# A graph layer on one core: list places by matrix products, flags in bf16 pairs, the leftover rows' work moved into the second stage

## The chip, the cores and the metric

The kernel runs on one core of a Trainium2 chip. The metric is the time of one execution on the device in microseconds. Before the change three runs gave 1202.37 us as their median (1200.91 to 1203.8).

## The reference

`x` has 100,000 nodes of 64 numbers. The list `src`, `dst` holds 25,000 random edges in both directions and a self loop per node, 150,000 entries, sorted by `dst`. What must be computed is

```python
h = jnp.maximum(_layernorm(x, axis=-1), 0.0)
def mlp(x): return jax.nn.relu(x @ W1 + b1) @ W2 + b2
m_ij = mlp(jnp.concatenate([h_i, h_j], axis=-1))     # i = src, j = dst
m_ji = mlp(jnp.concatenate([h_j, h_i], axis=-1))
out = x + h + segment_sum(m_ij, i) + segment_sum(m_ji, j)
```

with W1 of 128 x 128 and W2 of 128 x 64. For a self loop both concatenations are [h, h], which is why the kernel treats loops with the nodes. Each random edge stands in the list twice, once in each direction, and each of its list entries adds the same message once more for its mirror, so one message per entry is made and doubled (`w2d`).

## The kernel before

Nodes are cut into 98 chunks of 1024, a chunk into 8 windows of 128. Each window has 64 slots for edges; entries beyond 64 are the "leftover", dealt over 24 columns (`LCOLS`) of 128 lanes. Semaphores order everything by hand: each engine has its own program text, `then_inc` counts and `wait_ge` waits. In the setup and in some other places every VectorE instruction waits for the one before (`step`, `same`, `left`). `slot_loop` runs the body of a chunk for a range of chunks, so that a second piece of work can stand between two ranges.

**Setup.** VectorE reads the lists (128 x 1172 entries), drops loops (`kept_word`), finds where each window's entries start (`codes`, up to 8 window ends in a lane; `code_at`, the place; `code_win`, the window) and checks that the list is sorted (`falls`). POOL scatters the places into a table `starts` in DRAM with eight indirect DMAs, SP reads it back as `start_at`, and POOL gathers 256 entries for each window (`runs`). VectorE then shifts the kept entries together (L950 to L954, seven rounds), unpacks them, makes for each slot a flag of its rank (`is_rank`) and the neighbours' names (`ids`), deals the leftover (`l_chunk`, `l_first`, `l_local`, from the running ends of all 98 chunks, `chunk_end`), and makes `alone`, which a later check of doubles uses.

**Node stage** (`node_slot`, 98 chunks). VectorE sums, centres, reduces the squares and normalises; ScalarE squares and takes the root; TensorE turns, multiplies by W1 and W2 for the loops; POOL adds. A row of the table `T` gets h and the names of its neighbours. POOL does leftover transfers between chunks. After chunk 83 VectorE and ScalarE normalise the leftover's rows (`norm_left`, six instructions on 24 x 2 x 64 elements and two of ScalarE between them).

**Left groups.** Between the stages TensorE and ScalarE take the leftover rows through the layer in six groups of four columns, each a chain turn, copy, product, relu, product, copy. SP and POOL already load for the next stage meanwhile, and POOL looks up 16 of 24 columns of table words (`fetch_seen`).

**Edge stage** (`edge_slot`, 98 chunks). POOL gathers four columns of 128 table rows per chunk (L688) into one of four buffers (`GB`); before chunk t it waits until chunk t - 4 is out of its buffer. TensorE spreads the own rows with a one-hot (L1414), turns the gathered rows (L1418), multiplies (L1426, L1431) and sums into nodes (L1441). At chunks 12, 20, ... 60 VectorE compares for doubles (`match_lag`), and behind the last of them it joins the leftover's messages (L1264, 23 instructions). At the end POOL adds the 24 leftover columns to `out`, which waits for all stores of `out`.

## Time and profile before

| | |
|---|---|
| median of three runs | 1202.37 us |
| profiled execution | 1200.24 us |
| its span, first to last instruction | 1198.5 us |
| TensorE busy | 878.8 us (73%) |
| VectorE busy | 769.7 us (64%) |
| POOL busy | 736.7 us (61%) |
| ScalarE busy | 532.3 us (44%) |
| granted clock, mean | 0.918 |

Busy shares are means over four very different stretches (setup, node stage, left groups, edge stage), so none of them says which engine sets the time. For that the timeline of each stretch is read: which engine has no gap in it, and what ended the gaps of the others. The granted clock is a share of 2.4 GHz; 0.5 is the level of 1.2 GHz. Spans on POOL are rough.

### The profile page before, as it was taken

Reading aid. Unit: us, or ns where it says so; the run is one execution under the profiler, and the core shown is the slowest. Engines: PE = TensorE matmul, PEld = TensorE weight load, DVE = VectorE, ACT = ScalarE, POOL = GpSimd, SP = SyncE. Lnnn points to the kernel's source line nnn. Section 1 sums busy time; section 2 is a strip of 40 time slices with the busy share of each in tenths; the row PEclk is TensorE's granted clock in tenths of the full one; section 3 lists DMA queues with packets and bytes.
Section 4 is the critical chain, followed back from the end, with each engine's and each line's share of the span. In section 5 each row is a group of like instructions: output and inputs, shape, how many; then the busy total and the mean of one; then the engine's idle time right before and its main releaser. Section 6 shows DMA issues by size and latency. Waiting matters only on the chain.

```text
span 1198.5 us, 27377 instructions
## 1 busy us (share of the span) xinstructions
PE 878.8 (73%) x8658; PEld 513.3 (43%) x8658; DVE 769.7 (64%) x1621; ACT 532.3 (44%) x1111; POOL 736.7 (61%) x725
## 2 busy tenths in 40 slices
PE   0001099999699999689789889889887998888101
PEld 0001044344344444234457656666654666666101
DVE  7399988889898989888105555555556655554201
ACT  0001078687588888568324434334332443343000
POOL 2400058367268888554567777777777777777661
PEclk9999999999899999889659999989999999999555
DMA  8100056566366667445517777777776787776330
GB/s 275 27 0 30 0 190 208 185 200 208 133 202 203 225 220 225 135 150 189 163 36 212 233 212 221 216 220 223 223 223 181 215 240 226 228 218 188 66 19 6
DMA packets 126760, 202.95 MB, mean 169 GB/s; under 512 B 27949, under 2 KB 41104, under 8 KB 126608
## 3 DMA queue, kind: packets, MB, share of 16 engines
q1 hardware_dynamic: 103442, 182.31, 45.7%
q0 software_dynamic: 22368, 19.74, 10.7%
q8 instruction: 31, 0.51, 0.2%
q10 hardware_dynamic: 896, 0.20, 0.1%
q14 instruction: 23, 0.19, 0.1%
HBM read 114.65 MB, written 87.51 MB: 169 GB/s over the span
## 4 chain that ended last, share of the span: by engine, by line
PE 45%; POOL 19%; issue 13%; DVE 12%; DMA 8%; ACT 2%; SPq 0%; DVEq 0%; POOLq 0%; ACTq 0%
POOL shared L688 15%; PE bank_pair L1372 11%; PE bank_pair L1378 8%; DMA shared<-table,idx 5%; PE bank_pair L1349 5%; PE bank_pair L1366 5%; PE bank_pair L1426 3%; POOL out_dram L693 3%; PE bank_pair L1414 2%; PE bank_pair L1359 2%; PE bank_pair L1431 2%; PE bank_pair L1418 2%; DVE shared L954 1%; DVE shared L952 1%; PE bank_pair L1394 1%
## 5 line engine op out<-in xcount | busy, mean ns | idle before, releaser
L688 POOL DMA_INDIRECT shared<-table,idx x392 | 380.0, 969 | 133.3 <-issue 110.1
L643 POOL TENSOR_TENSOR n_xh<-nx,n_row 128x512 f32<-128x512 f32 x98 | 124.9, 1275 | 215.4 <-DVE hot L1138 178.9
L1230 DVE TENSOR_TENSOR shared<-bank_pair,shared 128x256 f32<-128x256 f32 x98 | 41.6, 424 | 189.2 <-ACT shared L849 189.2
L767 ACT ACTIVATE n_hid<-bank_pair,b1c 128x512 f32<-128x512 f32 x196 | 133.8, 684 | 36.3 <-PE bank_pair L1378 36.3
L1372 PE MATMUL bank_pair<-n_hid,w2d 128*64 128x512 f32 x392 | 149.3, 632 | 0.3 <-ACT n_hid L767 0.3
L845 ACT COPY shared<-bank_pair 128x512 f32<-128x512 f32 x98 | 57.5, 586 | 169.8 <-PE bank_pair L1418 165.4
L1414 PE MATMUL bank_pair<-shared 128*64 128x64 f32 x1568 | 117.6, 231 | 12.6 <-DVE shared L1212 7.5
L1378 PE MATMUL bank_pair<-n_hT,w1s 64*128 64x512 f32 x392 | 114.3, 661 | 12.0 <-ACT n_hT L782 12.0
L1414 PEld LDWEIGHTS bank_pair<-shared 128*64 128x64 f32 x1568 | 104.0, 144 | 21.5 <-issue 9.2
L1431 PE MATMUL bank_pair<-shared,w1x 128*128 128x512 f32 x196 | 111.9, 654 | 0.7 <-ACT shared L845 0.7
L1426 PE MATMUL bank_pair<-w2d,shared 128*128 128x64 f32 x784 | 108.9, 282 | 0.0
L1426 PEld LDWEIGHTS bank_pair<-w2d,shared 128*128 128x128 f32 x784 | 95.4, 192 | 12.0 <-issue 0.4
L1349 PE MATMUL bank_pair<-ident,n_row 128*128 128x128 f32 x392 | 66.1, 292 | 46.4 <-DVE n_row L1172 46.4
L1159 DVE TENSOR_REDUCE n_var<-n_sq 128x8 f32<-128x512 f32 x98 | 67.1, 685 | 47.4 <-ACT n_sq L772 47.4
L1349 PEld LDWEIGHTS bank_pair<-ident,n_row 128*128 128x128 f32 x392 | 42.3, 144 | 126.3 <-DVE n_row L1172 92.2
L1418 PE MATMUL bank_pair<-ident,shared 128*64 128x128 f32 x392 | 61.1, 279 | 46.2 <-DMA shared<-table,idx 45.9
L794 ACT ACTIVATE n_mT<-bank_pair,b2dc 128x512 f32<-128x512 f32 x98 | 67.4, 687 | 44.7 <-PE bank_pair L1372 44.7
L1245 DVE TENSOR_TENSOR shared<-bank_pair,shared 128x512 f32<-128x512 f32 x98 | 67.7, 691 | 28.2 <-PE bank_pair L1441 26.2
L1138 DVE TENSOR_TENSOR hot<-dl_slot,node_pairs 128x512 bf16<-128x512 bf16 x196 | 81.6, 416 | 0.0
L1441 PEld LDWEIGHTS bank_pair<-shared,hot 64*128 64x128 bf16 x2352 | 42.3, 97 | 79.0 <-issue 77.4
L1212 DVE TENSOR_SCALAR shared<-shared,node_col 128x512 f32<-128x512 bf16 x98 | 49.4, 505 | 39.0 <-PE bank_pair L1418 32.2
L772 ACT ACTIVATE n_sq<-n_cen 128x512 f32<-128x512 f32 x98 | 60.9, 621 | 27.2 <-DVE n_cen L1149 27.2
(300 smaller groups left out, 1507.5 us busy)
## 6 DMA issues: line engine op xcount, KB each, us to landing
shared<-table SPq DMA_DIRECT2D x99, 288.0 KB, 2.8
table<-n_row SPq DMA_DIRECT2D x98, 288.0 KB, 2.6
out_dram<-shared SPq DMA_DIRECT2D x99, 256.0 KB, 2.1
nx<-in_x_dram SPq DMA_DIRECT2D x98, 256.0 KB, 2.8
out_dram<-n_out SPq DMA_DIRECT2D x98, 256.0 KB, 2.0
shared<-out_dram SPq DMA_DIRECT2D x98, 256.0 KB
shared<-window_dst SPq DMA_DIRECT2D x98, 128.0 KB
shared<-table,idx POOLq DMA_INDIRECT x392
```

Source lines behind the costliest of these rows:

```text
L643: nc.gpsimd.tensor_tensor(n_xh[t % BB][:].rearrange("p (i o) d -> p i (o d)", o=2), nx[t % BB][:].rearrange("p (i o) d -> p i (o d)", o=2) ...
L688: pool.indirect_dma_start(out=rows[t % GB][:, i, :], out_offset=None, in_=T_words, in_offset=bass.IndirectOffsetOnAxis(ap=idx[:, i, t:t + ...
L767: nc.scalar.activation(n_hid[:, half], N_HID[half][:], ACT.Relu, bias=b1c[:]).then_inc(n_hid_set, 1)
L1138: return vec.tensor_tensor(to[:].rearrange("p i (q o) -> p i q o", o=2), dl_slot[:, :, bass.ds(t, 1), :].to_broadcast([P, TILES, P // 2, 2 ...
L1245: vec.tensor_tensor(by_half(e_out[u]), E_SUM[u][:, :, 0:TILES * D].rearrange("p h (i d) -> p h i d", d=D), by_half(e_base[(v + 2) % BB]), ...
L1349: last = turn(N_TURN[:, i * P:(i + 1) * P], n_row[v][:, i, RANKS:RANKS + 2 * D], ident[:])
L1372: last = mm(N_MT[half * D:(half + 1) * D, :], w2d[:], n_hid[:, half], start=True, stop=True)
L1378: mm(N_HID[half][:], w1s[q, :], n_hT[q, :], start=True, stop=True).then_inc(n_hid_made, 1)
L1414: mm(E_CAT[D:P, q], e_node[v][:, g // 2, RANKS + g % 2 * D:RANKS + (g % 2 + 1) * D], e_hotT[u][:, q], start=True, stop=True)
L1418: last = turn(E_CAT[0:D, i * P:(i + 1) * P], rows[v][:, i, RANKS:RANKS + D], ident[:])
L1426: last = mm(to[:, i * D:(i + 1) * D], e_hid[:, i * P:(i + 1) * P], w2d[:], start=False, stop=(i == TILES - 1))
L1431: mm(E_HID, w1x[:], e_cat, start=True, stop=True).then_inc(e_hid_made, 1)
```

## The change

1. The places of the windows no longer pass through DRAM. Each of a lane's eight codes is written as a one-hot over the 98 chunks (`in_chunk`) and a one-hot over the 8 windows of a chunk times its value (`in_rank`); eight accumulating products on TensorE put them at their place, and VectorE writes `start_at` from the result. The two `falls` instructions stand behind that.
2. `rank_slot` and `part_f` are written twice side by side in bf16, so that `is_rank` and `ids` are made from pairs of equal neighbours.
3. The leftover's deal comes from two products over chunks in place of four instructions over 24 x 98 elements.
4. Node chunk 0 is normalised while the lists are gathered.
5. `alone` is made between the stages; SP and POOL wait for it (`ALONE`) before they load for the edge stage.
6. `norm_left` is cut into four parts behind `match_lag` 1 to 4 (chunks 12, 20, 28, 36), its square and root on ScalarE at chunks 24 and 32, the left groups at chunks 44, 52, ... 84 of the edge stage, the join at chunk 92.

```diff
--- before.py
+++ after.py
-        NORM_AT = 84
+        SQUARE_AT = 24
+        ROOT_AT = 32
+        GROUPS_AT = range(44, 92, 8)
+        JOIN_AT = 92
...
@@ SP @@
-            sp.wait_ge(far_set, 1)
-            sp.dma_start(starts[0:1024, :]..., far_start[:]).then_inc(far_set, 16)
...
-            sp.wait_ge(start_put, 16 * 8)
-            sp.dma_start(start_at[0:NCH, :], starts[0:NW, :]...).then_inc(start_in, 16)
...
             sp.wait_ge(dl_stored, 16)
+            sp.wait_ge(equal_steps, ALONE)
@@ POOL @@
-            pool.wait_ge(code_set, 1)
-            pool.wait_ge(far_set, 17)
-            for i in range(8):
-                pool.indirect_dma_start(out=starts[:, :], ..., in_=code_at[:, i:i + 1], in_offset=None).then_inc(start_put, 16)
             pool.wait_ge(runs_set, 1)
...
             pool.wait_ge(table_done, 1)
+            pool.wait_ge(equal_steps, ALONE)
@@ ScalarE @@
+            square_node(0, 0)
+            root_node(0)
...
-                if to is dl_slot:
+                if to in (dl_slot, rank_slot):
                     nc.scalar.copy(to[:].rearrange("p t c o -> p (t c) o"), each(turned, 2)).then_inc(fields_copied, 1)
...
-            for n in range(GROUPS):
-                left_cat(n)
-                left_rest(n)
...
+            slot_loop(act, edge_slot, (4, SQUARE_AT), 4)
+            act.wait_ge(l_centred, 1)
+            nc.scalar.activation(l_x, l_cen, ACT.Square).then_inc(l_squared, 1)
+            slot_loop(act, edge_slot, (SQUARE_AT, ROOT_AT), 4)
+            act.wait_ge(l_var_set, 1)
+            nc.scalar.activation(l_std, l_var, ACT.Sqrt, bias=eps[:], scale=1.0 / D).then_inc(l_std_set, 1)
+            first = ROOT_AT
+            for n, stop in enumerate(GROUPS_AT):
+                slot_loop(act, edge_slot, (first, stop), 4)
+                left_cat(n)
+                left_rest(n)
+                first = stop
@@ VectorE, setup @@
-            step(vec.tensor_tensor(falls, d_raw, d_next, ALU.is_gt))
-            step(vec.tensor_reduce(counts[:, 1:2], falls, AX.X, ALU.add))
...
+            step(vec.tensor_scalar(code_is[:], codes[:], 0.0, None, ALU.is_gt))
+            step(vec.tensor_tensor(code_value[:], code_at[:], code_is[:], ALU.mult))
+            step(vec.tensor_scalar(code_chunk[:], code_win[:], 3, None, ALU.logical_shift_right))
+            step(vec.tensor_scalar(code_rank[:], code_win[:], R - 1, None, ALU.bitwise_and))
+            step(vec.tensor_tensor(in_chunk[:], each(code_chunk[:], NCH), chunk_no[:]..., ALU.is_equal))
+            step(vec.tensor_tensor(in_rank[:], each(code_rank[:], R), eight[:]..., ALU.is_equal))
+            vec.tensor_tensor(in_rank[:], in_rank[:], each(code_value[:], R), ALU.mult).then_inc(code_set, 1)
+            step(vec.tensor_scalar(past_end[:], win_no[:], float(LAST_WIN), float(E), ALU.is_gt, ALU.mult))
+            dve.wait_ge(starts_made, 1)
+            vec.scalar_tensor_tensor(out=start_at[0:NCH, :], in0=bank[5][0:NCH, 0:R], scalar=float(E), in1=past_end[0:NCH, :],
+                                     op0=ALU.min, op1=ALU.max).then_inc(runs_set, 1)
+            step(vec.tensor_tensor(falls, d_raw, d_next, ALU.is_gt))
+            step(vec.tensor_reduce(counts[:, 1:2], falls, AX.X, ALU.add))
...
-            dve.wait_ge(start_in, 16)
-            vec.memset(start_at[0:1, 0:1], 0).then_inc(runs_set, 1)
+            sum_node(0, 0, 0)
+            centre_node(0, 0)
+            dve.wait_ge(n_squared, 1)
+            vec.tensor_reduce(n_var[:], n_sq[:], AX.X, ALU.add).then_inc(n_var_set, 1)
+            dve.wait_ge(n_std_set, 1)
+            vec.reciprocal(n_inv[:], n_std[:]).then_inc(n_inv_set, 1)
+            norm_node(0, 0, 0)
...
+            def in_pairs(a):
+                return a.unsqueeze(2).to_broadcast([P, NT, RANKS // 2, 2])
+            vec.tensor_tensor(is_rank[:].rearrange("p n (h o) -> p n h o", o=2), in_pairs(rank_slot[:]...), ..., ALU.is_equal).then_inc(is_rank_set, 1)
...
+            for part in range(NAME_PARTS):
+                vec.tensor_tensor(ids_of[:, :, part], is_rank[:]..., in_pairs(part_f[:, part]), ALU.mult).then_inc(ids_steps, 1)
...
-            step(vec.tensor_tensor(ended, ends, dealt, ALU.is_le))
-            step(vec.tensor_reduce(l_chunk[:], ended, AX.X, ALU.add))
-            step(vec.tensor_tensor(ended, ends, ended, ALU.mult))
-            step(vec.tensor_reduce(l_first[:], ended, AX.X, ALU.max))
+            dve.wait_ge(ends_dealt, 1)
+            step(vec.tensor_tensor(l_local[:], deal_rank[:], bank[4][:, 64 + LCOLS:64 + 2 * LCOLS], ALU.subtract))
+            step(vec.tensor_copy(l_chunk[:], bank[4][:, 64:64 + LCOLS]))
@@ VectorE, stages @@
-            slot_loop(dve, node_slot, (LEFT_AT, NORM_AT), 4)
-            norm_left()
-            slot_loop(dve, node_slot, (NORM_AT, NCH - 2), 4)
+            slot_loop(dve, node_slot, (LEFT_AT, NCH - 2), 4)
             slot_loop(dve, node_slot, (NCH - 2, NCH + 3), 4)
+            same(vec.tensor_scalar(alone[c98], is_word[c98], -1.0, None, ALU.add))
+            same(vec.tensor_tensor(alone[c98], alone[c98], node_row[c98]..., ALU.mult))
+            same(vec.tensor_tensor(alone[c98], value[c98], alone[c98], ALU.subtract))
...
                 match_lag(lag)
+                norm_left(lag - 1)
...
+            slot_loop(dve, edge_slot, (first, JOIN_AT), 4)
             dve.wait_ge(l_msg_set, LCOLS // TILES)
@@ TensorE @@
+            for i in range(8):
+                last = mm(bank[5][0:NCH, 0:R], in_chunk[:, i, :], in_rank[:, i, :], start=(i == 0), stop=(i == 7))
...
-            for n in range(LCOLS // TILES):
+            def left_group(n, t):
                 pe.wait_ge(l_h_set, 1)
-                need(pe, l_cat_set, n)
+                pe.wait_ge(e_cat_set, t)
...
                 last.then_inc(l_msg_made, 1)
-            pe.wait_ge(l_msg_set, LCOLS // TILES)
+                pe.wait_ge(l_msg_set, n + 1)
...
+            for n, stop in enumerate(GROUPS_AT):
+                slot_loop(pe, edge_slot, (first, stop), 4)
+                left_group(n, stop)
+                first = stop
```

The order of the instructions on VectorE around the places of the windows, before (from `code_at` on; `shared` is a piece of a common buffer):

```order
L906 TENSOR_SCALAR code_at<-code_col,lane_first 128x8
L908 TENSOR_SCALAR is_sorted<-bank_pair 128x1
L909 TENSOR_SCALAR code_is<-codes,is_sorted 128x8
L910 TENSOR_TENSOR code_to<-code_win,code_spare 128x8
L911 TENSOR_TENSOR code_to<-code_to,code_is 128x8
L912 TENSOR_TENSOR code_to_i<-code_to,code_spare 128x8
L914 TENSOR_REDUCE counts<-code_is 128x1
```

and in the changed kernel:

```order
L918 TENSOR_SCALAR code_at<-code_col,lane_first 128x8
L919 TENSOR_SCALAR code_is<-codes 128x8
L920 TENSOR_TENSOR code_value<-code_at,code_is 128x8
L921 TENSOR_SCALAR code_chunk<-code_win 128x8
L922 TENSOR_SCALAR code_rank<-code_win 128x8
L923 TENSOR_TENSOR in_chunk<-code_chunk,chunk_no 128x784
L924 TENSOR_TENSOR in_rank<-code_rank,eight 128x64
L925 TENSOR_TENSOR in_rank<-in_rank,code_value 128x64
L926 TENSOR_SCALAR past_end<-win_no 128x8
L928 SCALAR_TENSOR_TENSOR start_at<-bank_pair,past_end 98x8
L931 TENSOR_TENSOR shared<-shared 128x1172
L932 TENSOR_REDUCE counts<-shared 128x1
```

What moved: the two instructions on the whole list (L892, L893 before) now stand behind the one that sets `start_at`, and three wider ones are new ahead of it.

On TensorE, the end of the node stage before (the last `n_mT` turns, then the first left groups):

```order
L1366 MATMUL bank_pair<-ident,n_mT 128x128 x4
L1372 MATMUL bank_pair<-n_hid,w2d 64x512 x2
L1366 MATMUL bank_pair<-ident,n_mT 128x128 x4
L1390 MATMUL bank_pair<-ident,shared 128x128 x4
L1394 MATMUL bank_pair<-shared,w1x 128x512
L1397 MATMUL bank_pair<-b2s,ones_b 128x256
L1399 MATMUL bank_pair<-w2d,shared 128x64 x4
L1390 MATMUL bank_pair<-ident,shared 128x128 x4
```

and in the changed kernel at chunk 44 of the edge stage (the last product of chunk 43's slot, a left group, the slot of chunk 44):

```order
L1494 MATMUL bank_pair<-shared,hot 128x64 x24
L1444 MATMUL bank_pair<-ident,shared 128x128 x4
L1448 MATMUL bank_pair<-shared,w1x 128x512
L1450 MATMUL bank_pair<-b2s,ones_b 128x256
L1452 MATMUL bank_pair<-w2d,shared 128x64 x4
L1467 MATMUL bank_pair<-shared 64x64 x8
L1471 MATMUL bank_pair<-ident,shared 64x128 x4
```

What moved: the six groups no longer stand in a row ahead of the edge stage; each stands between two chunks of it, eight chunks apart.

## Rows read from the trace of the kernel before

**Rows 1.** the page's chain that ended last, share of the span by engine

```profile
PE 45%; POOL 19%; issue 13%; DVE 12%; DMA 8%; ACT 2%; SPq 0%; DVEq 0%; POOLq 0%; ACTq 0%
```

**Rows 2.** timeline, VectorE, setup: start, busy us, op xcount [idle before <-releaser]

```profile
17.79 1.37 DVE L893 TENSOR_REDUCE counts<-shared 128x1 f32<-128x1172 f32 x1
...
27.09 0.23 DVE L906 TENSOR_SCALAR code_at<-code_col,lane_first 128x8 int32<-128x8 int32 x1
...
28.30 0.15 DVE L914 TENSOR_REDUCE counts<-code_is 128x1 f32<-128x8 f32 x1
...
34.43 0.43 DVE L935 CAST b2s<-b_own 128x512 bf16<-128x512 f32 x1
41.65 0.06 DVE L939 MEMSET start_at<- 1x1 int32 x1 [6.80 <-DMA start_at<-starts]
53.65 1.23 DVE L950 TENSOR_SCALAR shared<-shared 98x2048 int32<-98x2048 int32 x1 [11.93 <-DMA shared<-plist,start_at]
...
116.80 3.42 DVE L1015 TENSOR_TENSOR is_rank<-rank_slot,eight 128x3136 bf16<-128x3136 f32 x1
120.25 6.76 DVE L1021 TENSOR_TENSOR ids<-is_rank,part_f 128x3136 bf16<-128x3136 bf16 x2
...
139.24 0.69 DVE L1046 TENSOR_SCALAR shared<-shared 98x1024 f32<-98x1024 int32 x1
...
142.48 0.69 DVE L1145 TENSOR_REDUCE n_sum<-nx 128x8 f32<-128x512 f32 x1
```

**Rows 3.** timeline of TensorE, the turn of node chunk 1

```profile
151.18 1.11 PE L1349 MATMUL bank_pair<-ident,n_row 128*128 128x128 f32 x4
```

**Rows 4.** timeline of VectorE around `norm_left` in the node stage

```profile
487.96 0.69 DVE L1159 TENSOR_REDUCE n_var<-n_sq 128x8 f32<-128x512 f32 x1 [0.42 <-ACT n_sq L772]
...
491.96 0.69 DVE L1159 TENSOR_REDUCE n_var<-n_sq 128x8 f32<-128x512 f32 x1 [0.42 <-ACT n_sq L772]
...
495.46 3.34 DVE L1127 TENSOR_REDUCE shared<-shared 128x48 f32<-128x3072 f32 x1
...
526.64 0.69 DVE L1159 TENSOR_REDUCE n_var<-n_sq 128x8 f32<-128x512 f32 x1 [0.42 <-ACT n_sq L772]
```

**Rows 5.** timeline of VectorE and POOL, start and end of the second stage

```profile
576.80 0.69 DVE L1182 TENSOR_TENSOR n_out<-bank_pair,n_xh 128x512 f32<-128x512 f32 x1 [2.58 <-PE bank_pair L1366]
...
578.32 0.96 POOL L688 DMA_INDIRECT shared<-table,idx  x1 [7.75 <-SPq L535]
...
620.97 1.14 POOL L688 DMA_INDIRECT shared<-table,idx  x1 [2.98 <-PE bank_pair L1418]
...
629.83 1.02 POOL L688 DMA_INDIRECT shared<-table,idx  x1 [3.97 <-DVE shared L1240]
...
1102.88 0.95 POOL L688 DMA_INDIRECT shared<-table,idx  x1 [0.30 <-issue]
```

**Rows 6.** timeline of TensorE, left groups

```profile
585.43 2.08 PE L1394 MATMUL bank_pair<-shared,w1x 128*128 128x512 f32 x2 [0.68 <-ACT shared L817]
...
592.11 2.08 PE L1394 MATMUL bank_pair<-shared,w1x 128*128 128x512 f32 x2 [0.68 <-ACT shared L817]
```

**Rows 7.** timeline of TensorE, edge chunks

```profile
632.89 1.15 PE L1414 MATMUL bank_pair<-shared 128*64 128x64 f32 x16
...
667.32 1.15 PE L1414 MATMUL bank_pair<-shared 128*64 128x64 f32 x16
...
930.41 1.97 PE L1414 MATMUL bank_pair<-shared 128*64 128x64 f32 x16 [7.50 <-DVE shared L1212]
...
934.74 1.08 PE L1431 MATMUL bank_pair<-shared,w1x 128*128 128x512 f32 x2
```

**Rows 8.** windows, 28 to 30 us: engines, granted clock, DMA share, GB/s

```profile
28.00:30.00 2.00, 0.00 (x0) 0.00 (x0) 1.89 (x5) 0.00 (x0) 1.17 (x1) 1.00 0.07 28
```

**Rows 9.** the page's costliest groups: xcount | busy, mean ns | idle before

```profile
L1138 DVE TENSOR_TENSOR hot<-dl_slot,node_pairs 128x512 bf16<-128x512 bf16 x196 | 81.6, 416 | 0.0
```

**Rows 10.** timeline of VectorE, the join of the left rows

```profile
922.11 7.34 DVE L1264 SCALAR_TENSOR_TENSOR shared<-shared,l_same 128x64 f32<-128x64 f32 x23
```

More of the change, by code:

```diff
@@ L760, in _ @@
             act.wait_ge(parts_set, 1)
-            nc.scalar.copy(part_f[:], part_i[:]).then_inc(parts_copied, 1)
+            nc.scalar.copy(part_f[:].rearrange("p a n o -> p (a n) o"), each(part_i[:].rearrange("p a n -> p (a n)"), 2)
+                           ).then_inc(parts_copied, 1)
             def relu_node(t, half):
@@ L1017, in _ @@
[L1017 to L1023 removed]
+            dve.wait_ge(over_summed, 1)
+            step(vec.tensor_copy(left_total[:], bank[4][:, 0:1]))
```

246 lines of the change are left out of this document (131 added, 115 removed).

## The prediction

> **What bounds the kernel now.** Read the page's chain of waits first, since shares of busy time average over stages with different limits: TensorE holds 45% of it, POOL 19% [rows 1]. Those are two stages. In the first (one chunk of 1024 nodes each 4.0 us, 98 chunks) TensorE sets the pace; in the second POOL does, which issues four indirect gathers per chunk. Before both lies a setup that is almost one chain of VectorE instructions.
>
> The timeline of the setup on VectorE [rows 2] shows where the work stands that the change touches. The reader is to see four things: the two instructions on `falls` ahead of the list places, the hole between the end of that stretch and the memset of `start_at` at 41.65 us, the three wide bf16 instructions (L1015, L1021), and the stretch from the end of L1021 (127.0) to `alone` (L1046, 139.24). TensorE's turn of node chunk 1 stands at 151.18 [rows 3]: from there on the node stage runs at its own pace, so the setup's gain is read at that instruction.
>
> The node stage is broken at 495 us: VectorE takes L1127 and the rest of `norm_left` [rows 4]. The same instruction of two chunks four apart stands 34.7 us apart instead of 16.0 (4 x 4.0).
>
> For the second stage the queue of POOL is the view to read [rows 5]. POOL begins at 578.32, issues 32 descriptors without a gap, is held 2.98 and 3.97 us, and then issues from 629.83 to 1102.88 in 371 steps of 1.275 us, 5.10 us a chunk. TensorE meanwhile does the six left groups (6.67 us from one to the next, at the 1.2 GHz level) [rows 6], begins edge chunk 0 late, and then needs 34.43 us for eight chunks, 4.30 each [rows 7], so it catches up with POOL. So the 40 us of left groups are nearly hidden already: what POOL waited for them is under 7 us.
>
> **Places of the windows.** The `falls` pair leaves the path: 2 x 1.37 plus steps, 2.8 us; `code_at` starts at 24.3 instead of 27.09. From `code_at` to L914 the small steps go at 0.2 us each (27.09 to 28.30, six). Then: `code_at` 0.26, four small ones 0.8, `in_chunk` with 784 elements 1.0 (between 0.69 for 512 and 1.37 for 1172), two of 64 elements 0.5: 26.8. TensorE's eight small products: a row has eight fp32 products of 64 columns in 1.97 us at the 1.2 GHz level [rows 7]; with hand-over I take 2.2, bounds 1.0 and 4.0. One VectorE step: `start_at` is set at 29.3. Eight scatters, their landing, the read back and the wait all go. The eight gathers of the lists need 12.0 us from there (41.65 to 53.65), so data is in at 41.3. The list store itself is no bar: the DMA engines are idle again at 28 to 30 us (share 0.07) [rows 8].
>
> VectorE now has more to do in that shadow: `falls` 2.8, the stretch from L914 to the end of L935 6.6 (it stood beside the scatters), and node chunk 0's five instructions with two hand-overs to ScalarE, 4.3. Sum 13.7, so VectorE comes to L950 at 43.0, 1.7 us after the data. Gain 53.65 - 43.0 = 10.6; bounds 8 (products 4 us) and 11.5.
>
> **Flags.** L1015 and L1021 cost 3.42 + 6.76 = 10.2 for 3 x 3136 elements, 1.08 ns each. The pair pattern that the change gives them stands in `hot`: 512 elements in 416 ns [rows 9], against 690 for 512 elements of fp32 in L1145. Without a fixed part of 0.15 (the size of L914) that is half the time per element: 3 x 1.8 = 5.4. ScalarE's wider copies of `rank_slot` and `part_f` lie beside `pair` copies and `is_rank`, 0.3 at most comes through. Gain 4.5; bounds 0 (no pairing) and 5.2.
>
> The Trainium skill, "VectorE: DVE Perf Modes", section "What auto-detection actually checks", asks that every tensor be 16-bit with step 1; by it the old `ids` product, bf16 but repeating one element eight times in its last dimension, stays at one element a cycle, and the pair form goes at two. The trace agrees: 1.08 ns each in L1021, half of that in `hot`.
>
> **Deal of the leftover.** From the end of L1021 to L1046 12.3 us, four instructions of 2352 elements among them. Now 13 steps for the ends and 8 after, 21 of 0.2, two of them a little wider: 4.5. TensorE's two products of 48 columns lie beside five VectorE steps (1.0). Gain 7.8; bounds 6.5 and 8.5.
>
> **`alone`** leaves the setup: L1046 to L1145, 3.2 us. It comes back between the stages, where POOL and SP now wait for it: last `n_out` ends at 577.49, plus 3.2 gives 580.7, against POOL's 578.32: 2.4 us back.
>
> **Node chunk 0** is normalised in the shadow. Before, L1145 (142.48) to the turn of chunk 1 (151.18) took 8.7. Now TensorE turns chunk 0 at once, waits for `hot` (sum, centre, flag: 1.75), and its hidden product at the 1.2 GHz level ends about 4.7 after `deal_set`: 4.8. Gain 3.9; bounds 2 and 4.5.
>
> Setup together: 10.6 + 4.5 + 7.8 + 3.2 + 3.9 = 30.0.
>
> **`norm_left` out of the node stage**: 34.7 - 16.0 = 18.7; bounds 17 and 19. Where it goes, VectorE blocks for 2.4 (a lag) + 3.4 (L1127's size) at four places of the second stage, and ScalarE for a square of the same size. TensorE may stop some 2 us each time; POOL has three chunks, 15 us, in hand. Nothing there.
>
> **Second stage.** POOL's queue is 416 issues before and after. If it runs through, chunk 97 is issued 524.6 - (2.98 + 3.97 - 0.6) = 518.2 after its start: 6.35 gained. Against it stands how late TensorE is at chunk 97, since the last store, which POOL's additions wait for, hangs on it. Slack is 5.10 - 4.30 = 0.80 a chunk, 6.4 in the eight chunks between left groups. A left group at the 2.4 GHz level: of 6.67, twice 0.68 is waiting, the rest shrinks by 1.97/1.15 [rows 7] to 3.1; with 1.36 of waits and 0.4 for the copy-out that TensorE now waits for, 4.9, an estimate. Then nothing adds up. At the lower level it is 7.1, and 1.5 to 2 more until the clock is back: 9, which is 2.6 over the slack. The join at chunk 92: 23 steps, 7.34 us of VectorE [rows 10]. Before, a block of 11.4 (match, reduce and join) stopped TensorE for 7.50; one of 7.7 will stop it for 3.8, plus 1.5 at the lower level, and only five chunks (4.0) are left to make it good. I take 3 us of lateness in all: 3.4 gained; bounds +6.4 and -12 (every group at the lower level: six times 2.6 plus the join's rest).
>
> **Sum**: 30.0 + 18.7 - 2.4 + 3.4 = 49.7. The profiled execution took 1200.24 (span 1198.5): 1150.5. The median of the runs shown, 1202.37, lies 2 us above it, so I put the median of the changed kernel at 1151.
>
> **Rivals.**
> (A) TensorE takes over in the second stage. Each left group has three waits of half a us and more; if the granted clock falls in each, lateness grows by 2.6 a group, to 16 after six, POOL's 15 us are used up and the join comes on top. Against the forecast about 12 us: 1163. For it: TensorE stayed at the lower level through all six groups before, although it was busy 80% of that time [rows 6]. Against it: with edge chunks behind it the clock was back some 4 us after a stop, at 934 (L1431 in 1.08, where the same size takes 2.08 at the lower level) [rows 6, 7].
> The Trainium skill, "TensorE: Matmul & The Clock Gate", section "A second HAM failure mode: psum-queue depth-cycling", says that small pauses between groups of matmuls make the clock swing between its levels, and that throughput goes into getting back. By it the groups that the change spreads over six places would each cost the higher price, as in this rival.
> (B) The flags keep one element a cycle, for instance since an 8-wide dimension stands between: 4.5 us less, 1155. `hot` speaks against it.
> (C) Slower than before: TensorE now starves at the start of the stage (POOL does 16 look-ups before chunk 4) and then gets each chunk just in time. If the clock never came back, a chunk would cost 4.30 x 1.71 = 7.4, 2.3 over POOL's 5.10: 98 x 2.3 = 222 us, 1372. It decides from about 22 such chunks (50 / 2.3). Against it: chunks at that level leave no gap at all, and without gaps the clock came back at 934 [rows 7].
> (D) TensorE is never late and the setup gives its upper bounds: 1144.
>
> **Chances.** Forecast 0.70 (own range 1145 to 1158), A 0.16, B 0.06, D 0.05, C 0.03. The range from 1143 to 1165 takes A and B in. Faster by over 0.2% (2.4 us, about what a measurement can tell from no change): 0.96; within it 0.01; slower 0.03.
>
> **What would show it.** In the changed kernel: `start_at` set near 29 us and the first list step (98x2048) near 43, with no wait for DMA ahead of it; `is_rank` and `ids` near 1.8 us each; the turn of node chunk 1 near 121; no hole in the node stage after chunk 84; its last `n_out` near 529 and POOL's first edge gather 3 us later; POOL without a wait over 1 us until chunk 97's gather, some 518 us after its first; TensorE waiting for gathers between the left groups (if it never does, A holds). The forecast is wrong if POOL waits for TensorE in the second stage, if VectorE waits for the lists, or if a left group takes over 7 us.

## The result and the profile after

The changed kernel took 1165.86 us (median of 4 runs, 1165.3 to 1170.85) against 1201.64 us of the kernel before (4 runs beside it, 1200.24 to 1203.8): ratio 0.9696, 95% interval 0.9665 to 0.9727, 35.8 us faster. In a second comparison, on another occasion, it was 1167.67 against 1202.95 us, ratio 0.9714 (0.969 to 0.9737), 35.3 us faster. The forecast was 1151 with the range 1143 to 1165: the sign and most of the gain are there, about 14 us of it are missing, and the time lies just outside the range.

The page of the changed kernel: span, busy times, and the chain that ended last, by engine.

```profile
span 1164.4 us, 27220 instructions
PE 882.9 (76%) x8678; PEld 521.5 (45%) x8678; DVE 758.0 (65%) x1633; ACT 531.4 (46%) x1111; POOL 751.2 (65%) x719
PE 59%; DVE 13%; POOL 12%; issue 8%; DMA 4%; ACT 2%; SPq 0%; DVEq 0%; POOLq 0%; ACTq 0%
```

Against [rows 1] the chain has moved from POOL to TensorE. That looks like rival A. It isn't proof: the chain steps back through whoever released last, and the sections below show how much of the missing time lies in POOL's queue.

**Setup.** Timeline of the changed kernel, all engines (start, busy us, engine, line, operation, idle before):

```profile
27.10 2.80 PE L1373 MATMUL bank_pair<-in_rank,in_chunk 128*98 128x8 f32 x16 [27.10 <-DVE in_rank L925]
30.02 0.17 DVE L928 SCALAR_TENSOR_TENSOR start_at<-bank_pair,past_end 98x8 int32<-98x8 f32 x1 [2.98 <-PE bank_pair L1373]
...
40.54 1.15 POOL L642 DMA_INDIRECT shared<-plist,start_at  x1 [0.30 <-issue]
...
42.89 0.69 DVE L972 SCALAR_TENSOR_TENSOR n_row<-n_cen,n_inv 128x512 f32<-128x512 f32 x1
43.50 1.22 DVE L994 TENSOR_SCALAR shared<-shared 98x2048 int32<-98x2048 int32 x1
...
103.35 1.79 DVE L1055 TENSOR_TENSOR is_rank<-rank_slot,eight_b 128x3136 bf16<-128x3136 bf16 x1
105.17 3.49 DVE L1062 TENSOR_TENSOR ids<-is_rank,part_f 128x3136 bf16<-128x3136 bf16 x2
...
116.66 0.18 DVE L1096 CAST l_chunk_i<-l_chunk 128x24 int32<-128x24 f32 x1
...
121.51 1.11 PE L1401 MATMUL bank_pair<-ident,n_row 128*128 128x128 f32 x4
```

The reader is to see that L994, the first step on the lists, stood at 53.65 in [rows 2] and stands at 43.50 now, right behind node chunk 0's normalisation and with no wait of its own (the eighth gather of the lists is issued at 40.54, and these gathers land 2.6 us or more after their issue, so the data were there only just before); and that the turn of node chunk 1 [rows 3] moved from 151.18 to 121.51, 29.7 us.

**Between the stages.** VectorE's last `n_out`, then `alone`, then POOL's first edge gather:

```profile
527.37 0.69 DVE L1226 TENSOR_TENSOR n_out<-bank_pair,n_xh 128x512 f32<-128x512 f32 x1 [2.57 <-PE bank_pair L1418]
...
529.95 1.22 DVE L1242 TENSOR_TENSOR shared<-shared 98x1024 f32<-98x1024 f32 x1
...
531.97 0.96 POOL L696 DMA_INDIRECT shared<-table,idx  x1 [10.84 <-DVE shared L1242]
```

POOL's first gather stood at 578.32 [rows 5]: 46.35 us earlier, where the forecast's terms up to this point make 30.0 + 18.7 - 2.4 = 46.3. In these two traces all that is missing lies behind it. That the two numbers meet so closely is partly luck: the terms measured 29.7, 19.8 and 3.1, and in the eleven other traces of kernels that are the same up to here the first gather stands between 531.64 and 535.19.

**The second stage.** From POOL's first gather to its first addition of a leftover row the kernel before took 1118.92 - 578.32 = 540.6 us, the changed one 1085.03 - 531.97 = 553.1. It should have become 3.4 shorter and became 12.5 longer in these two traces. POOL issues 416 descriptors in this stretch, so it splits into three: their own durations, the gaps between them, and the last wait, for the last store of `out`. The instruction behind the last wait, first in the kernel before, then in the changed one:

```profile
1118.92 1.63 POOL L693 DMA_INDIRECT out_dram<-shared,l_goal_i  x1 [5.08 <-DMA out_dram<-shared]
```
```profile
1085.03 1.64 POOL L701 DMA_INDIRECT out_dram<-shared,l_goal_i  x1 [10.47 <-DMA out_dram<-shared]
```

The last wait grew by 5.4 us; and the durations (both kernels' gathers by source line, in ns: min/median/max, then the first and the last start in us; before and then after):

```profile
L688 POOL DMA_INDIRECT shared<-table,idx x392: 940/945/1948, 578.3 to 1102.9; - x196
```
```profile
L696 POOL DMA_INDIRECT shared<-table,idx x392: 947/952/3542, 532.0 to 1063.2; - x196
```

The maximum went from 1.95 to 3.54 us, and an ordinary one takes 7 ns more. The timeline of the changed kernel shows four places, VectorE's instruction with POOL's issue beside it: one issue under a reduction, and then three long ones, the longest two of the stage among them:

```profile
623.15 3.35 DVE L1183 TENSOR_REDUCE shared<-shared 128x48 f32<-128x3072 f32 x1 [0.33 <-DVE ids L1109]
623.81 0.95 POOL L696 DMA_INDIRECT shared<-table,idx  x1 [0.30 <-issue]
...
667.89 3.36 DVE L1185 SCALAR_TENSOR_TENSOR shared<-shared 128x3072 f32<-128x3072 f32 x1
669.00 3.07 POOL L696 DMA_INDIRECT shared<-table,idx  x1 [0.30 <-issue]
...
749.24 1.19 DVE L1107 TENSOR_TENSOR ids<-shared 98x992 f32<-98x992 f32 x1
749.66 1.59 POOL L696 DMA_INDIRECT shared<-table,idx  x1 [0.30 <-issue]
...
752.18 3.36 DVE L1193 SCALAR_TENSOR_TENSOR shared<-shared 128x3072 f32<-128x3072 f32 x1
752.82 3.54 POOL L696 DMA_INDIRECT shared<-table,idx  x1 [0.30 <-issue]
```

The longest two lie under the two instructions of `norm_left` that read two tiles of SBUF. Each issue ends 0.82 us after the VectorE instruction over it: 671.25 and 672.07, 755.54 and 756.36, and for the smaller L1107 750.43 and 751.25. Its reduction L1183, just as long but with one source, leaves the issue under it at 0.95 us.

### The profile page after: what moved, and what is told of

Same layout as the page of the kernel before. It is cut to its first block, busy times and chain, and to the rows that moved or that the text cites. A ratio compares the mean times of both kernels' runs of the same rounds, so it can differ in the third digit from the quotient of the medians.

```text
span 1164.4 us, 27220 instructions
## 1 busy us (share of the span) xinstructions
PE 882.9 (76%) x8678; PEld 521.5 (45%) x8678; DVE 758.0 (65%) x1633; ACT 531.4 (46%) x1111; POOL 751.2 (65%) x719
## 3 DMA queue, kind: packets, MB, share of 16 engines
q0 software_dynamic: 22112, 19.74, 10.9%
## 4 chain that ended last, share of the span: by engine, by line
PE 59%; DVE 13%; POOL 12%; issue 8%; DMA 4%; ACT 2%; SPq 0%; DVEq 0%; POOLq 0%; ACTq 0%
PE bank_pair L1424 12%; PE bank_pair L1430 9%; POOL shared L696 8%; PE bank_pair L1479 6%; PE bank_pair L1467 6%; PE bank_pair L1484 5%; PE bank_pair L1401 5%; PE bank_pair L1418 5%; PE bank_pair L1471 3%; POOL out_dram L701 3%; PE bank_pair L1494 3%; DMA shared<-table,idx 2%; PE bank_pair L1411 2%; POOL shared L655 1%; DVE shared L998 1%
## 5 line engine op out<-in xcount | busy, mean ns | idle before, releaser
L696 POOL DMA_INDIRECT shared<-table,idx x392 | 390.5, 996 | 132.0 <-issue 109.8
L788 ACT ACTIVATE n_hid<-bank_pair,b1c 128x512 f32<-128x512 f32 x196 | 133.6, 683 | 35.3 <-PE bank_pair L1430 35.3
L1467 PE MATMUL bank_pair<-shared 128*64 128x64 f32 x1568 | 120.5, 234 | 28.4 <-DVE shared L1255 23.3
L1467 PEld LDWEIGHTS bank_pair<-shared 128*64 128x64 f32 x1568 | 106.4, 146 | 37.8 <-issue 15.3
L1484 PE MATMUL bank_pair<-shared,w1x 128*128 128x512 f32 x196 | 116.7, 680 | 0.7 <-ACT shared L848 0.7
L1479 PE MATMUL bank_pair<-w2d,shared 128*128 128x64 f32 x784 | 115.5, 294 | 0.0
L1479 PEld LDWEIGHTS bank_pair<-w2d,shared 128*128 128x128 f32 x784 | 101.6, 203 | 12.5 <-issue 1.6
L1471 PE MATMUL bank_pair<-ident,shared 128*64 128x128 f32 x392 | 64.4, 289 | 39.7 <-DMA shared<-table,idx 39.6
L1288 DVE TENSOR_TENSOR shared<-bank_pair,shared 128x512 f32<-128x512 f32 x98 | 67.7, 691 | 33.2 <-PE bank_pair L1494 31.0
L1401 PE MATMUL bank_pair<-ident,n_row 128*128 128x128 f32 x392 | 65.7, 291 | 12.8 <-DVE n_row L972 12.0
L854 ACT CAST shared<-shared 128x256 bf16<-128x256 f32 x98 | 39.7, 405 | 68.4 <-DVE shared L1273 68.4
```

The lines of the kernel that those rows point to most:

```text
L696: pool.indirect_dma_start(out=rows[t % GB][:, i, :], out_offset=None, in_=T_words, in_offset=bass.IndirectOffsetOnAxis(ap=idx[:, i, t:t + ...
L788: nc.scalar.activation(n_hid[:, half], N_HID[half][:], ACT.Relu, bias=b1c[:]).then_inc(n_hid_set, 1)
L1401: last = turn(N_TURN[:, i * P:(i + 1) * P], n_row[v][:, i, RANKS:RANKS + 2 * D], ident[:])
L1467: mm(E_CAT[D:P, q], e_node[v][:, g // 2, RANKS + g % 2 * D:RANKS + (g % 2 + 1) * D], e_hotT[u][:, q], start=True, stop=True)
L1471: last = turn(E_CAT[0:D, i * P:(i + 1) * P], rows[v][:, i, RANKS:RANKS + D], ident[:])
L1479: last = mm(to[:, i * D:(i + 1) * D], e_hid[:, i * P:(i + 1) * P], w2d[:], start=False, stop=(i == TILES - 1))
```

## The experiments

The theories that the expectations name. **T**: POOL's queue sets the second stage, and TensorE only its last 10 us, because the join at chunk 92 leaves it late; **A**: rival A of the prediction, TensorE with its left groups and its clock sets it. **P**: an issue of POOL is held while VectorE runs certain instructions on SBUF; **Q**: something else makes the issues long. **S** and **N** are told where they come up. The sums in the texts are over the 416 issues from the first gather to the last look-up. All kernels are the changed one with one edit, if nothing else is said.

### The end of the stage: join, groups, look-ups

`early`:
```
-        GROUPS_AT = range(44, 92, 8)
-        JOIN_AT = 92
+        GROUPS_AT = range(40, 88, 8)
+        JOIN_AT = 84
```


> The six left groups stand at chunks 40, 48 to 80 and the join of the left messages at 84 instead of 92. Theory T (the join comes too late: TensorE is 10 us behind the gathers at chunks 94 to 97 and POOL waits 10.5 us for the last stores): with 13 chunks behind the join the delay is made good, POOL's last wait falls to 4 to 5 us, time 1160. Theory A (TensorE's left groups and its clock set the second stage): the same six groups and stops, so POOL's last wait and the time stay within 1.5 us, 1166.

`no_join` leaves out the 23 instructions of the join:
```
-            for c in reversed(range(LCOLS - 1)):
-                left(vec.scalar_tensor_tensor(out=l_msg[:, c, :], ...))
```


> The 23 instructions of the join at chunk 92 are left out (messages of a run are not added up). Theory T: POOL's last wait goes from 10.5 to about 5 us, time 1160.5. Theory A: the join matters only by its own block, 1 to 2 us: 1164.

`no_groups`:
```
-                left_group(n, stop)
...
-                left_cat(n)
-                left_rest(n)
...
-            dve.wait_ge(l_msg_set, LCOLS // TILES)
+            left(vec.memset(l_msg, 0.0))
```


> The six left groups of TensorE and ScalarE are left out (the left messages are zero), the join stays at 92. Theory T: the stalls of POOL near 850 us go (3 us), the late join stays: 1162 to 1163. Theory A: with the groups all that TensorE is late goes, 12 us: 1154.

Measured beside the kernel before (1203.5 us, 7 runs): `early` 1165.89 us (1161.27 to 1170.79; ratio 0.9702, 0.9666 to 0.9738), `no_join` 1160.68 (0.9637, 0.961 to 0.9663), `no_groups` 1164.77 (0.9674, 0.9649 to 0.9699). POOL's first addition in the traces of `early` and of `no_join`:

```profile
1080.27 1.64 POOL L701 DMA_INDIRECT out_dram<-shared,l_goal_i  x1 [4.13 <-DMA out_dram<-shared]
```
```profile
1083.82 1.64 POOL L701 DMA_INDIRECT out_dram<-shared,l_goal_i  x1 [3.72 <-DMA out_dram<-shared]
```

The last wait falls from 10.47 to 4.13 and 3.72 us, as T said. One reading of it is not exact: in the nine traces of kernels that keep the join at 92 and 16 look-ups first it lies between 6.9 and 11.8 us. Both values are below all nine. In `early` and in `no_join` TensorE turns chunk 97's rows 2.7 us after the issue of their last gather has ended, in the changed kernel 9.1. The time of `no_join` is T's (1160.5). The time of `early` is not: it came out at A's 1166, and four runs scatter over 9.5 us, so it can't be told from the changed kernel. What it is worth is read from its trace alone (stage 547.35 instead of 553.06 and 549.63 us).

Without the groups the last wait is 7.33, within the nine. So A falls: with all six groups gone only 1 to 3 us are gained, not 12. The clock says the same. From 785 to 1040 us, in steps of 5 us, the granted clock is below 0.9 in 6 of 51 steps of the changed kernel, in 10 of its second trace and in 10 of `no_groups`. POOL has no gap over 0.8 us in the stage of `no_groups`, where the changed kernel has one of 1.27 and one of 1.04; but it has none in `centre_one` either, which keeps the groups, so those two gaps aren't shown to be the groups' price.

What the late join does to TensorE stands in the windows of the changed kernel (us; busy us of PE, PEld, DVE, ACT, POOL; granted clock; DMA share; GB/s):

```profile
1040.00:1045.00 5.00, 5.00 (x53) 3.35 (x52) 3.53 (x12) 1.70 (x4) 3.78 (x5) 0.69 0.35 101
1045.00:1050.00 5.00, 1.78 (x30) 0.90 (x29) 4.46 (x16) 0.37 (x1) 3.78 (x5) 0.99 0.57 172
1050.00:1055.00 5.00, 3.93 (x25) 3.14 (x25) 3.51 (x10) 1.58 (x3) 3.78 (x5) 0.50 0.37 89
1055.00:1060.00 5.00, 5.00 (x44) 3.41 (x44) 1.91 (x6) 1.46 (x3) 3.78 (x5) 0.50 0.57 166
1060.00:1065.00 5.00, 5.00 (x65) 3.74 (x64) 2.70 (x8) 1.95 (x4) 3.78 (x5) 0.98 0.73 218
```

TensorE stands for most of five us while VectorE joins, works the next ten at 0.50 of its clock (1.2 GHz), and is back at 2.4 GHz from 1060.46 on, where it begins to turn the rows of chunk 94. Four chunks are left then, at about 0.8 us made good in each.

`seen8`:
```
-        SEEN_FIRST = 16
+        SEEN_FIRST = 8
```


> Of the 24 look-ups of POOL 8 instead of 16 stand ahead of chunk 4, 16 instead of 8 behind the last gather. Theory T (POOL's queue sets the stage, TensorE only its last 10 us): every gather from chunk 4 on comes 8 x 1.27 = 10 us earlier, the look-ups at the end lie in the 10.5 us that POOL waited there; time 1156. Theory A (TensorE sets it): TensorE ends no earlier than by the 19 us gap at its start, the wait at the end shrinks only by what is queued in it and the clock falls stay: 1163 to 1166.

Measured 1159.43 us (1157.76 to 1164.11), ratio 0.9631 (0.9607 to 0.9654). The last wait is 0.97 us, as T said; the expected 10 us (1156) came to 6 to 8, since POOL now meets TensorE on the way: one gap of 3.85 us at 841, four of 0.97 to 1.32. A's 1163 to 1166 falls here too.

### How long an issue takes

`centre_one` leaves out the subtraction of the mean:
```
-                    vec.scalar_tensor_tensor(out=l_cen, in0=each(l_sum, D), scalar=-1.0 / D, in1=l_x, ...)
+                    vec.tensor_scalar(l_cen, l_x, 1.0, 0.0, ALU.mult, ALU.add)
```


> In norm_left's second part the centring, an instruction with two sources in SBUF (128x3072), is replaced by one of the same size with one source (l_x times 1 plus 0; the left messages are then wrong). Theory P (an issue of POOL is held while VectorE runs an instruction with two sources in SBUF): the issue under it takes 0.95 us instead of 3.07, the one under the fourth part, which is unchanged, 3.54 as before; sum of issue times 413.8 down to 411.5. Rival Q (any long instruction of VectorE, or the queue itself, holds it): about 3 us or as long as the instruction lasts at both places. The time moves by 2 us at most, 1164.

Measured 1165.4 us, ratio 0.9711 (0.968 to 0.9742). The timeline of `centre_one` at the two places:

```profile
663.30 1.21 DVE L1111 TENSOR_TENSOR ids<-ids 98x1008 f32<-98x1008 f32 x1
664.39 2.03 POOL L696 DMA_INDIRECT shared<-table,idx  x1 [0.30 <-issue]
664.54 1.76 DVE L1185 TENSOR_SCALAR shared<-shared 128x3072 f32<-128x3072 f32 x1
...
750.00 3.36 DVE L1192 SCALAR_TENSOR_TENSOR shared<-shared 128x3072 f32<-128x3072 f32 x1
750.63 3.55 POOL L696 DMA_INDIRECT shared<-table,idx  x1 [0.30 <-issue]
```

The unchanged place still takes 3.55. At the other the expectation was wrong: it is 2.03 and not 0.95. The new instruction does 3072 elements in 1.76 us, twice the rate of the old one (3.36), and the issue ends 0.12 us after it. So "two sources" is too narrow: a single-source instruction at the double rate holds an issue as well, but a reduction at the single rate doesn't. The Trainium skill, "SBUF — State Buffer", section "Who interferes with whom", says just this: VectorE's second SBUF port pair is GpSimd's only one; an instruction with two SBUF inputs keeps GpSimd from reading, one in a two-port mode keeps it out altogether, a reduction doesn't. The traces agree: 3.07, 3.54 and 2.03 us against 0.95. That the issue is held at its read in the one case and at its write in the other would fit the 0.82 and the 0.12 us that were left behind the two kinds; no run separated them. The sum of the issue times stayed at 413.8, where 411.5 was expected: what was saved here came back elsewhere, within the scatter of that sum (412.6 to 416.4 in the nine traces of kernels that leave these instructions as they are).

`norm_back` puts the four parts of `norm_left`, with ScalarE's square and root, back at chunk 84 of the node stage:
```
-                match_lag(lag)
-                norm_left(lag - 1)
+                match_lag(lag)
...
+            slot_loop(dve, node_slot, (LEFT_AT, NORM_AT), 4)
+            for n in range(4):
+                norm_left(n)
```


> norm_left goes back into the node stage at chunk 84 (as in the kernel before), all else as in the changed kernel. The node stage is 18.7 us longer (POOL's first edge gather near 551). Theory P: in the second stage the two long issues go (2.1 and 2.6 us) and the sum of issue times falls from 413.8 to 409; second stage 5 us shorter, net 14 us slower than the changed kernel: 1180. Rival Q: the second stage does not change, 1184.5.

Measured 1181.44 us, ratio 0.9814 (0.9773 to 0.9855), 13.8 slower than the changed kernel in the second comparison. That is near P's 1180, but the interval of 5 us to either side holds Q's 1184.5 too, so the trace has to decide. The sum of issue times is 409.3, as P said, and the longest is now (gathers by source line of `norm_back`, ns)

```profile
L696 POOL DMA_INDIRECT shared<-table,idx x392: 946/952/1513, 554.1 to 1083.3; - x196
```

so `norm_left` in the second stage costs 3.4 to 4.5 us of issue time there against the 18.7 it was to free in the node stage (POOL's first gather stands at 554.11, 21 to 22 us later than in the two traces of the changed kernel): still right to move it, but not at the price of nothing. The stage itself, though, did not become 5 us shorter, as P also said: it took 551.1 us. What that means is taken up behind `hot_norm`.

`hot_one` makes `hot` of the second stage with one source (the comparison with the slots' nodes is left out):
```
-                    one_hot(hot[v], t).then_inc(e_hot_set, 1)
+                    vec.tensor_scalar(hot[v][:], node_pairs[:]..., 1.0, None, ALU.is_equal)...
```


> In the second stage the instruction that makes `hot` (two bf16 sources in SBUF) is replaced by one of the same shape with one source (sums come out wrong). Theory P: the issues longer than 0.98 us between 600 and 1065 us fall from 71 to 30 or fewer, the sum of issue times from 413.8 to 403 to 406, so the time by 8 to 10 us: 1157. Rival Q (the issues are longer for another reason, say DMA traffic or the phase of the queue): the sum stays above 411 and the time at 1164 to 1166.

and `hot_norm` has this and `norm_back` together (theory S stands in its expectation):

> Both edits that each took 4 to 5 us off the sum of issue times, together: norm_left back in the node stage, and `hot` in the second stage made by an instruction with one source (sums come out wrong). Theory P (each VectorE instruction of these kinds holds POOL by itself): the sum falls from 412.7 to 413.8 to 403 to 405.5, about that of the kernel before (401.9 and 406.3). Theory S (the sum is set by the phase in which the queue stands, whatever runs): it does not add up, 408 or more.

`hot_one` took 1165.45 us (1158.05 to 1170.72; ratio 0.9693, 0.9641 to 0.9746): no difference that can be told, so P's 1157 did not come. Its sum is 408.7, where P said 403 to 406 and Q over 411; that is 4 to 5 us less, and between 600 and 1060 us 48 of 352 issues are longer than 0.98 us instead of 70, where P said 30 or fewer. So P was right in direction and too high in size. A likely reason is that the new form is again one of the kind that holds (0.29 us for 512 elements instead of 0.42), only shorter. `hot_norm` took 1179.27 us with a sum of 402.9: the two shares add up (413.2 - 3.9 - 4.5 = 404.8), so S falls. P stands for the issue times, with the wider class of instructions.

But the time of the stage does not follow the sum one for one:

| trace | 416 issues | gaps between | last wait | stage | last gather behind the first |
|---|---|---|---|---|---|
| changed kernel, mean of two | 413.2 | 129.4 | 8.7 | 551.3 | 531.3 |
| `norm_back` | 409.3 | 130.9 | 10.9 | 551.1 | 529.2 |
| `hot_one` | 408.7 | 132.2 | 11.2 | 552.2 | 529.9 |
| `hot_norm` | 402.9 | 132.5 | 11.4 | 546.8 | 524.4 |

In `hot_norm` the last gather is issued 7 us earlier, as POOL's queue has it, but of the 10.3 us off the sum only 4.5 reach the end of the stage: 3.1 come back as gaps, 2.7 as last wait. TensorE is further behind there: at chunk 84 it turns the rows 12.2 us after the issue of their gathers in `hot_norm`, 8.0 and 10.6 in the two traces of the changed kernel, and at chunk 97, behind the join, 10.3 against 9.1 and 5.6. These are single traces, and gaps and last wait scatter by some us, so the split is rough.

`hot_late` moves `hot` behind the comparison:
```
                 if live:
-                    need(dve, e_sum_made, t - 3)
-                    one_hot(hot[v], t).then_inc(e_hot_set, 1)
...
                     vec.tensor_tensor(e_eqs, e_eqs, e_eq, ALU.add).then_inc(e_checked, 1)
+                    need(dve, e_sum_made, t - 3)
+                    one_hot(hot[v], t).then_inc(e_hot_set, 1)
```


> The same instructions, but `hot` of a chunk stands behind the comparison and its addition on VectorE instead of ahead of the first subtraction, so about 1 us later against POOL's issues. Theory P: the work is the same and only the coincidences change, so the share of issues over 0.98 us (70 of 352 between 600 and 1060 us) moves by over 15 and the sum of issue times by over 2.5 us, in either direction, with an undisturbed issue of 0.951. If phase plays no part: 66 to 74 and 412 to 415.

Measured 1166.99 us, ratio 0.9686 (0.9646 to 0.9725). The sum is 410.5, 2.7 less, and 66 of 352 issues are long. The count is what was expected if phase plays no part, the sum moved by just over the 2.5 us of P: nothing is decided by it. Of the issues that overlap `hot`, 22 of 84 are long instead of 56 of 86, but those that overlap the two instructions next to it went from 42 of 210 to 68 of 199. The coincidences moved from one instruction to its neighbours.

### How much one trace may say

> The changed kernel once more, beside the others on one chip. Theory P+T: sum of POOL's 416 issue times 412 to 415 us, the undisturbed issue 0.951 us, POOL's last wait 8 to 12 us; time 1166 to 1168. If POOL's last wait or the sum comes out elsewhere by over 3 us, single readings of them in the other runs carry that much noise.

> The kernel before once more on this chip, for its undisturbed issue (0.944 us in the first trace, 0.951 in every trace of the changed kernel and its variants). If the 7 ns belong to the chip or the run, it now takes 0.951 and the sum of issue times is near 404.7 instead of 401.9; if they belong to the kernel, 0.944 and 401.9 again.

> A third trace of the kernel before: the first two gave 540.6 and 547.2 us from POOL's first gather to its first addition. Theory N (the trace on which the forecast rests was on the short side): 544 to 548; otherwise 540 to 542.

The second stage from five traces, summed from POOL's timeline (us):

| trace | first gather | 416 issues | gaps between | last wait | stage |
|---|---|---|---|---|---|
| before, as shown | 578.32 | 401.9 | 133.6 | 5.1 | 540.6 |
| before_again | 577.08 | 406.3 | 134.1 | 6.8 | 547.2 |
| before_third | 576.57 | 404.1 | 133.9 | 4.6 | 542.6 |
| after | 531.97 | 413.8 | 128.8 | 10.5 | 553.1 |
| after_again | 533.03 | 412.7 | 130.1 | 6.9 | 549.6 |
| mean before | 577.3 | 404.1 | 133.9 | 5.5 | 543.4 |
| mean after | 532.5 | 413.2 | 129.4 | 8.7 | 551.3 |

The whole times were 1200.24, 1205.63 and 1199.79 before, 1166.08 and 1163.6 after. The last wait of `after_again`, 6.9, is not the 8 to 12 that was expected; it differs by over 3 us from the first trace, so a single reading of it carries that much noise. The same holds for the sum in the kernel before: `before_again` kept the 0.944 but gave 406.3, not 401.9. Theory N of the last expectation (the trace of before was on the short side) is undecided: 542.6 lies between its two ranges, though the shown trace is the shortest of three. In the scatter of 4 to 6 us the stage is 7.9 us longer after the change, not 12.5: issues +9.1, gaps -4.5, last wait +3.2. The gathers of at most 0.98 us, those that nothing held, take 0.944 in the mean in all three traces of before and 0.951 to 0.952 in all traces of the changed kernel and its variants: the 7 ns belong to the kernel (416 times, 2.9 us). Where they come from was not found.

### One term of the setup undone

`flat_flags`:
```
-            vec.tensor_tensor(is_rank[:].rearrange("p n (h o) -> p n h o", o=2), in_pairs(rank_slot...), ...)
+            vec.tensor_tensor(is_rank[:], each(rank_slot..., RANKS), ...)
```
and the same in the two products.

> Only the flags are put back to the plain form (one element repeated eight times in the last dimension), everything else as changed. By the pair theory is_rank and the two products take 3.42 and 3.38 each instead of 1.8 each, 4.9 us together; TensorE's turn of node chunk 1 moves from 121.5 to 126.4 and the time by 4.9, to 1171. If the flags are not on the path, the turn stays at 121.5.

Measured 1173.95 us (1172.66 to 1174.63), ratio 0.9759 (0.9745 to 0.9774), 6.3 more than the changed kernel beside it. VectorE in its timeline:

```profile
103.41 3.43 DVE L1055 TENSOR_TENSOR is_rank<-rank_slot,eight_b 128x3136 bf16<-128x3136 bf16 x1
106.87 6.76 DVE L1062 TENSOR_TENSOR ids<-is_rank,part_f 128x3136 bf16<-128x3136 bf16 x2
```

10.19 us against 5.28, so 4.9, and TensorE's turn of node chunk 1 stands at 126.49 instead of 121.51 (5.0). The rest of the 6.3 is within the scatter. The flags are on the path, and the pair form is what makes them faster.

### A version that beats both

Groups at 40 to 80, join at 84, and 12 look-ups first; run twice, as `seen12_early` and as `combined`, and once more with `hot` in the later place as `combined_hot_late`.

> Left groups at 40 to 80 and join at 84, and 12 look-ups ahead of chunk 4 instead of 16. Theory T: of POOL's last wait (4.1 us with the early join alone) nothing is left, since four more look-ups (5.1 us) lie in it; the last additions start 4 us earlier than with the early join alone and 10 us earlier than in the changed kernel, 1156. Theory A: 1163 to 1166.

> Left groups at 40 to 80, join at 84, 12 look-ups ahead of chunk 4, as before, now beside the changed kernel on one chip. Theory T: POOL's last wait under 1 us, 6 to 9 us faster than the changed kernel, about 1159. Theory A: within 3 us of it.

> The combined kernel (groups at 40 to 80, join at 84, 12 look-ups first) with `hot` in the later place. If the later place lowers the sum of issue times, the time falls by as much below the combined kernel's 1160; if it raises it, by as much above. Range 1154 to 1165.

1159.87 us (ratio 0.9662, 0.9633 to 0.9691) and 1160.94 (0.9659, 0.9629 to 0.9689); the changed kernel beside the second took 1167.67 (0.9714, 0.969 to 0.9737). So it is 6.7 us faster than the changed kernel and 42 faster than the one before, and the intervals of the two kernels in that comparison do not overlap. POOL's last wait is gone (0.3 us in both traces). A's range is missed both times; T's 6 to 9 us were met by the second run, and its 1156 was too low for the first: its additions start at 1078.14, 2.1 us earlier than in `early` and not 4. `combined_hot_late` took 1159.2 (0.9625, 0.9569 to 0.9681): its sum of issue times is 409.7 against 412.6 and 416.4, but it lost the difference to new gaps (138.9 against 131.2 and 131.6). It isn't shown to be better.

## Why the prediction was wrong where it was

**Right, by its steps.** `start_at` came at 30.02 against 29.3 (the products took 2.8 us, not 2.2, within their bounds); L994 at 43.50 against 43.0, bound by VectorE as told, but with the lists in shortly before it and not at 41.3; the flags at 1.79 each against 1.8, with 4.9 gained against 4.5; the deal 7.5 gained against 7.8; the turn of chunk 1 at 121.51 against 121; no hole in the node stage, which became 19.8 us shorter against 18.7; `alone` back between the stages, 3.1 us against 2.4. Together 46.35 against 46.3 in the shown traces, the misses cancelling, and 44.8 in the means of the table. In a left group at the 2.4 GHz level (790.71 to 795.73) the estimate of 4.9 us was 5.0.

**Right in size, by two misses.** "I take 3 us of lateness in all": the last wait grew by 3.2 in the mean, and by 5.4 in the shown trace. But the join had been given 3.8 us of stop and 1.5 at the lower level; TensorE was 4.8 us behind the gathers before it and 11.6 two chunks later, 6.8 more, and then made good no more than 0.8 to 0.9 a chunk. Most of the left groups' lateness was gone by then, as forecast (4.8 us at chunk 92 with them, 3.2 in `no_groups`). That the total came near 3 is luck: the join cost 1.5 us more than it had been given, and at chunk 97 TensorE was 9.1 us behind in one trace and 5.6 in the other, against 2.9 in the kernel before.

**Where it failed.** The step is "If it runs through, chunk 97 is issued 524.6 - (2.98 + 3.97 - 0.6) = 518.2 after its start", with the sentence on `norm_left`'s blocks, "POOL has three chunks, 15 us, in hand. Nothing there." Chunk 97's last gather was issued 531.2 us after the first. The step took the time of an issue as a constant, 1.275 us a step [rows 5], and asked only whether POOL waits for anybody. It asked what VectorE's blocks do to TensorE, and not what they do to POOL's issues, which wait for no semaphore in that time and still last longer. That term was priced at nothing and measured 9.1 us: 3.9 to 4.7 from the two long instructions of `norm_left` (`norm_back`, and the 2.1 and 2.6 us of the two issues), 2.9 from the 7 ns, whose cause is open, and about 2 that are left over, which more coincidences with the short instructions would explain (70 and 67 long issues between 600 and 1060 us after, 50, 61 and 58 before), though no run isolates them. The other part, 6.35 us of POOL's waits that should go, measured 4.5: the old waits went, and 2.0 us of new ones came near 850, where the left group at 52 met the lower clock, in the second trace 1.3 more near 890. By the forecast's own list this was a sign against it: POOL did wait in the second stage, 1.27 and 1.29 us at the longest in the two traces.

The 9.1 us are a share in a sum, not what the run would get back without them. `hot_norm` brought the sum back to that of the kernel before and got 4.5 us of stage time. What holds the end there is most likely the late join: the last wait is 11.4 us, and of the kernels with 16 look-ups first only those without the join at chunk 92 have a short one (4.13 and 3.72). The two misses, POOL's longer issues and the join's lateness, stand one behind the other, and no run undid both; the nearest is `combined_hot_late`, where shorter issues came back as gaps.

In sum, from the means: 44.8 - 7.9 = 36.9, where 49.7 was forecast; 11.3 of the 12.8 are the second stage, 1.5 the start of it. The runs gave 35.8 and 35.3.

The price could have been had: in the trace of before the longest gather lies beside an instruction of `match_lag` with two sources in SBUF, and ends 0.81 us after it.

```profile
877.36 1.17 DVE L1052 TENSOR_TENSOR ids<-shared 98x976 f32<-98x976 f32 x1
877.39 1.95 POOL L688 DMA_INDIRECT shared<-table,idx  x1 [0.30 <-issue]
```

**The rivals.** A named the right size for the wrong reason: TensorE's chain share rose and its clock did fall near some groups, but as often without them, and `no_groups` gives back 1 to 3 us, not 12. Its "join comes on top" was right: the join at 92 is what keeps TensorE late at the end. The clock came back each time, so C didn't come. B is excluded by the 1.79 us of the flags, D by the second stage.

## To carry to other kernels

Where one engine issues descriptors back to back, the time of one issue is not a constant: price every instruction that another engine gets beside it, above all long ones of VectorE that read two SBUF tiles or run at the double rate, by what the slow tail of the issues in the present trace coincides with. A price found in this way is an upper bound of what its removal gives back, as long as another engine stands close behind (10.3 us off the issues gave 4.5 here). Work that must end before the last wait of a stage needs more room behind it than its own length: the block, and then the chunks at half clock. And look at more than one trace of the kernel before: a stage of 540 us scattered by 6 us here, more than several terms of the sum.

## What the chip showed beyond that

An indirect issue of POOL that takes 0.95 us alone took 3.07, 3.08, 3.54 and 3.55 us under a 3.36 us VectorE instruction with two SBUF sources, 2.03 under one of 1.76 us with one source at the double rate, and 0.95 under reductions of the same size. Beside the shorter instructions of the second stage only some issues are long: 56 of 86 beside `hot`, which reads two bf16 tiles of SBUF, but 18 of 114 beside L1288, which has one of its two sources in PSUM. The gather with a quiet neighbourhood took 0.944 us in three traces of one program and 0.951 in every trace of the other and its variants; why is open. Executions of one kernel scattered more than the 0.2% that the forecast counted on: by 2 us (`flat_flags`) to 12.7 us (1158.05 to 1170.72, `hot_one`), and by 3.6 to 7.6 us for the kernel before, so that edits worth under some 4 us could be judged by their traces only.
